# Value products in six steps, a gate product moved into the spread, fewer filler matmuls, and a re-ordered hand-over between sequences

## The chip, the cores and the metric

The kernel runs on one core of a Trainium2 chip. The metric is the device time of one execution in microseconds. The core has five engines that run their own instruction streams: TensorE (PE, matmuls), VectorE (DVE), ScalarE (ACT, with function tables that must be loaded), GpSimd (POOL), and SyncE (SP), which issues the DMAs. They are tied together by semaphores alone.

## What is computed

A decoder layer on 8 sequences (B = 8) of 256 tokens with width 128: a 64-head causal self-attention with softplus gates and sinks, a cross-attention over 1601 context rows with quantised (ternary-weight) projections, and a mixture of a shared expert and 8 routed experts. Each is followed by a residual and a layer norm.

```python
# attention 1: 4 branches x 16 heads of width 8
w = softplus(scores / sqrt(key_self)[:, :, None, :]);  w = where(causal, w, 0.0)
w = w * sigmoid(SCALE * w)
w = where(w < sinks, 0.0, w)
total = sum(w, axis=-1, keepdims=True) + sinks + 1e-06
out = einsum('bhts,bhsd->bhtd', w / total, v) + sinks / total * v_null
y = einsum('bntc,ncd->bntd', context, W_O) + W_O_bias      # mean over branches
...
# attention 2: bit_linear = RMS norm, 8-bit activations, ternary weights
scores = einsum('bhgnd,bhsd->bhgns', q, k);  attn = softmax(scores, axis=-1)
return bit_linear(layernorm(out), wo)
...
# experts: expert 0 is the shared one, 8 routed ones take their tokens
shared_out = silu(x @ wg.T) * (x @ wu.T) @ wd.T
top_id = argmax(x @ gate_w.T);  score = sigmoid(max(x @ gate_w.T))
xe = where((top_id == e)[:, None], x * score, 0.0)         # for each e
acc = acc + silu(xe @ wg.T) * (xe @ wu.T) @ wd.T
```

## The kernel before, in words

The program is written by hand: every engine's order of work is fixed in the code, and a wait on a semaphore stands wherever work of another engine is needed. It runs a pipeline over the sequences. **Stage i** (i = 0 to 7) holds attention 1 of sequence i and attention 2 of earlier sequences, and from i = 3 on the experts of sequence i − 3. After stage 7 follows a tail, with what is left of attention 2 and the experts of the last three sequences. Each stage has three parts on every engine.

1. `attention1(i)`: four groups g of four heads. PE makes the scores (L935), ACT the softplus (L680), POOL the causal mask (L552), ACT the silu (L695, one of 128x1280 for each head, after loading another function table at L687), DVE the threshold against the sinks with the row sums (L1516), and PE the value products (L1031). The experts' products are set between them: `gate_product` and `up_product` (L1093), `down` (L1120), ACT's `gate` (L722), DVE's `hidden` (L1676).
2. `between(i)`: a table of steps, `BETWEEN` (L77; `FIRST` for the first sequence), gives the order of the hand-over. In it, `av0` to `av2` are the three parts of group 3's value products, `copy` is DVE's copy of attention 1's sums out of PSUM (L1545), `nat` the transposes of it (L846), `h7`, `up7`, `up8`, `h8`, `down8` steps of the last experts, `x0` to `x7` the projections of the next sequence, `m` a unit of score maxima of attention 2 (scores L1142, maxima by DVE L1600), `s` a softmax unit, `out3` the experts' end and output.
3. The long stage, `maxima_and_softmax2`: the rest of attention 2's maxima and softmaxes (scores L1158, exponentials L754, value products L1171). `C_AT` says at which of its steps a piece of the next context is projected.

**The value products.** `values(b, g, j)` with j = 0, 1, 2 sends the products of a group in seven parts, each of them one product for each of the four heads, 28 products a group. A head's masked weights lie in five units: U1, U2, U3 use all 128 rows of keys, U0 and U4 two halves of 64 rows (r = 0 and 1) that belong to different blocks of queries. The four heads of a part have their results in four different column tiles of the array. The order is U0 r0, U4 r0 | U1, U2, U3 | U4 r1, U0 r1, and the last part waits on semaphore `av1_top`, which the first raises. A product of 32-bit numbers is two records in the trace, so that a group is 56.

**The spread.** When a sequence has been routed, `spread_inputs` (L1087) sends each expert's per-token factor to all partitions, as four broadcasts of two experts each, into the banks S[0], S[1], MISC, S[0]. DVE multiplies each by the tokens (L1667), which raises `xe`. The fourth broadcast waits for the first multiplication, as it uses its bank again. Then expert 0's gate and up products follow, waiting for all four. From stage 3 on this stands in group 1; the last three sequences do it in the tail.

**Fillers.** `keep_busy(n, bank)` (L919) sends n matmuls whose result nobody reads. From stage 3 on there are 15 of them in a stage: 3 in group 0 and 1 between the scores, 5 around `tail` (`TAIL_GAP`), 6 ahead of `route` (`ROUTE_GAP`), 1 ahead of the spread (`SPREAD_GAP`).

**The quantised output.** In group 0 of attention 1, ACT copies the transposed quantised output of attention 2 to SBUF (L736, `OQT`), after the table load and ahead of the group's four silus; PE then multiplies it by the output projection (L1202), DVE adds the residual (L1658, L1660) and norms it, and the routing follows.

## Time and profile before

| | us |
|---|---|
| median of 3 runs (range) | 1740.49 (1737.11 to 1742.57) |
| the profiled execution's own time | 1734.92 |
| its span | 1733.1 |
| stages 0, 1, 2 | 169.59, 163.02, 171.92 |
| stage 3 | 187.78 |
| stages 4, 5, 6 | 180.95, 180.94, 180.96 |
| stage 7 | 178.26 |
| tail | 295.30 |

| engine | busy, share of the span |
|---|---|
| PE | 1344.5 us, 78% |
| DVE | 1217.0 us, 70% |
| ACT | 970.9 us, 56% |
| POOL | 491.0 us, 28% |

A stage is counted from the start of its first table load on ACT to the next one's; the first begins at 24.38 us. The profiled execution took 1.8 us more than its span, and 5.6 us less than the median. Stages 4 to 6 repeat to a hundredth or two, so one of them, stage 5 (897.64 to 1078.58), can stand for them.

### The profile page before, as it was taken

The numbers are of one execution on the slowest core, as the hardware profiler recorded it, in microseconds if no ns is written. First come the engines' busy times: TensorE is split into PE (matmuls) and PEld (weight loads), VectorE is DVE, ScalarE is ACT, GpSimd is POOL, SyncE is SP. The second block draws the span as 40 slices with busy tenths as digits, with TensorE's granted clock in tenths as the row PEclk, the third lists the DMA queues.
The fourth block names the chain that finished last, engine by engine and source line by source line (L and its number), as shares of the span: only waits on it lengthen the run. The fifth ranks groups of instructions, "written<-read, shape, count | busy, mean of one in ns | idle before, by whom it ended". The sixth has DMA issues, their size and how long they took to land. (4 is left out here: it accounts for less than half of the span.)

```text
span 1733.1 us, 23959 instructions
## 1 busy us (share of the span) xinstructions
PE 1344.5 (78%) x9011; PEld 594.2 (34%) x9011; DVE 1217.0 (70%) x2230; ACT 970.9 (56%) x1505; POOL 491.0 (28%) x574
## 2 busy tenths in 40 slices
PE   3275477568888988889889988898889882787878
PEld 1023223113324542255225522462246220116157
DVE  4274287967787788798879887888878782673133
ACT  0370661065677646774777467746775672572831
POOL 6153441342404313251323242514053101000000
PEclk9966556555999899999999999999999895799999
DMA  5101200120012001200120011101120001000000
GB/s 170 58 1 35 93 15 5 74 65 1 24 58 63 1 9 68 60 13 1 63 61 24 1 49 51 49 1 35 51 60 2 8 11 40 1 1 5 1 1 7
DMA packets 35412, 57.88 MB, mean 33 GB/s; under 512 B 2984, under 2 KB 27056, under 8 KB 33376
## 3 DMA queue, kind: packets, MB, share of 16 engines
q1 hardware_dynamic: 35296, 56.35, 10.1%
q8 instruction: 71, 1.16, 0.3%
q14 instruction: 45, 0.37, 0.1%
HBM read 42.78 MB, written 13.57 MB: 33 GB/s over the span
## 5 line engine op out<-in xcount | busy, mean ns | idle before, releaser
L754 ACT ACTIVATE PRB<-SS 128x512 f32<-128x512 f32 (+1 forms) x728 | 398.3, 596 | 210.4 <-PE SS L1158 210.0
L1600 DVE TENSOR_REDUCE PRB<-ZP 128x2 f32<-128x802 f32 x296 | 292.4, 988 | 98.0 <-PE ZP L1142 97.5
L1516 DVE SCALAR_TENSOR_TENSOR PRB<-PRB,SINKS 128x320 f32<-128x320 f32 x512 | 283.6, 621 | 85.5 <-ACT PRB L695 85.2
L1158 PE MATMUL SS<-QS,KS 64*128 64x512 bf16 x780 | 237.2, 400 | 92.0 <-ACT PRB L754 52.0
L552 POOL TENSOR_SCALAR_AFFINE_SELECT PRB<-PRB 64x512 f32<-64x512 f32 x256 | 189.4, 740 | 198.5 <-ACT PRB L680 183.2
L1600 DVE TENSOR_REDUCE PRB<-ZMA 128x2 f32<-128x802 f32 x216 | 213.4, 988 | 41.8 <-PE ZMA L1142 41.1
L1171 PE MATMUL ZMA<-PRB,V 128*9 128x512 f32 (+1 forms) x1664 | 225.4, 618 | 0.7 <-ACT PRB L746 0.6
L680 ACT ACTIVATE PRB<-ZP 128x512 f32<-128x512 f32 x216 | 123.0, 615 | 63.7 <-PE ZP L935 62.2
L695 ACT ACTIVATE PRB<-PRB 128x1280 f32<-128x1280 f32 x128 | 154.3, 1261 | 2.6 <-POOL PRB L552 2.3
L1158 PEld LDWEIGHTS SS<-QS,KS 64*128 64x128 f16 x780 | 61.1, 96 | 264.4 <-ACT PRB L754 196.5
L935 PE MATMUL ZP<-QS,KS 64*64 64x256 bf16 (+1 forms) x592 | 100.0, 330 | 62.3 <-ACT PRB L680 31.0
L1142 PE MATMUL ZP<-KS,QS 64*128 64x401 f16 x592 | 127.0, 373 | 23.4 <-DVE PRB L1600 23.0
L1031 PE MATMUL ZMA<-PRB,V 64*9 64x256 f32 (+1 forms) x1792 | 141.4, 455 | 3.4 <-DVE PR L1563 3.4
L722 ACT ACTIVATE PR<-SS 128x512 f32<-128x512 f32 x72 | 42.7, 593 | 158.1 <-PE SS L1093 158.1
L545 POOL TENSOR_TENSOR LST<-LST,NHALF 128x2 f32<-128x2 f32 x24 | 16.7, 696 | 339.0 <-DVE LST L1352 339.0
L1142 PE MATMUL ZMA<-KS,QS 64*128 64x401 f16 x432 | 88.0, 367 | 16.3 <-DVE PRB L1600 16.2
L1676 DVE TENSOR_TENSOR PR<-SS,PR 128x512 f32<-128x512 f32 x72 | 49.5, 687 | 71.4 <-PE SS L1093 49.8
L846 PE MATMUL ZMA<-identF,PR 128*128 128x128 f32 x320 | 58.6, 330 | 37.5 <-DVE PR L1545 32.8
L1120 PE MATMUL MISC<-FD,PR 128*128 128x128 f32 x576 | 78.4, 280 | 0.0
L1120 PEld LDWEIGHTS MISC<-FD,PR 128*128 128x128 f32 x576 | 76.3, 195 | 4.9 <-issue 1.3
L1093 PE MATMUL SS<-XE,FG 128*128 128x256 f32 x256 | 71.5, 403 | 6.3 <-ACT PR L722 6.3
L680 ACT ACTIVATE PRB<-ZMA 128x512 f32<-128x512 f32 x104 | 63.6, 611 | 22.1 <-PE ZMA L1031 11.8
(242 smaller groups left out, 1865.2 us busy)
## 6 DMA issues: line engine op xcount, KB each, us to landing
QS<-q_scr SPq DMA_DIRECT2D x32, 384.0 KB
CIN<-in_ctx_t SPq DMA_DIRECT2D x8, 768.0 KB
q_scr<-PRB SPq DMA_DIRECT2D x8, 768.0 KB, 3.5
KS<-k_scr SPq DMA_DIRECT2D x16, 312.0 KB
k_scr<-KT SPq DMA_DIRECT2D x8, 416.0 KB, 4.5
KS<-k_scr SPq DMA_DIRECT2D x16, 208.0 KB
KS<-k_scr SPq DMA_DIRECT2D x32, 96.0 KB
KS<-k_scr SPq DMA_DIRECT2D x16, 104.0 KB
```

The costliest lines, as they stand in the source:

```text
L552: pool.affine_select(out=own, in_=own, compare_op=ALU.is_ge, fill=0.0, base=0, pattern=[[0, 2 * BR], [1, QB]], channel_multiplier=-1).then ...
L680: act.activation(dst, src, ACT.Softplus, scale=ZSCALE).then_inc(sem["zsp"], 1)
L695: act.activation(v, v, ACT.Silu, scale=GATE).then_inc(sem["gated"], 1)
L754: act.activation(PR2[0:n, u % 8, :], S[u % 2][0:n, :], ACT.Exp).then_inc(sem["sexp"], 1)
L935: return pe.matmul(Z[u % 3][rows, cols:cols + BR * QB], KS1[r, n, keys], q[:, block // 2, :, QB * (block % 2):QB * (block % 2) + QB], star ...
L1031: return pe.matmul(dst, V1[rows, v, h, :], PRB[rows, h % 8, col:col + 256].rearrange("p (b t) -> p b t", b=BR), start=(unit, r) in (("U0", ...
L1120: last = pe.matmul(MISC[:, ts(t)], HT[:, e % 2, c * T + t * P:c * T + (t + 1) * P], FD[:, e, c, :], start=(e == 0 and t == 0 and c == 0), ...
L1142: last = pe.matmul(bank2[:, r, 0:MCOLS], QS2[half(r), b % 2, n, g, ts(t)], KS2[half(r), b % 2, n, CHUNKS[c]:CHUNKS[c] + MCOLS], start=True ...
L1158: pe.matmul(bank[0:n, :], KS2[half(kv % 2), b % 2, kv // 2, n4 * P:n4 * P + n], QS2[half(kv % 2), b % 2, kv // 2, :, :].rearrange("p g t - ...
L1171: last = pe.matmul(ACC[32 * c:32 * c + DH + 1, :], V2[0:n, b % 3, n4, 4 * q + c, :], PR2[0:n, (4 * g4 + c) % 8, :], start=n4 == 0, stop=n4 ...
L1516: ins = dve.scalar_tensor_tensor(out=v, in0=v, scalar=SINKS[:, NH * br + h:NH * br + h + 1], in1=v, op0=ALU.is_ge, op1=ALU.mult)
L1600: dve.tensor_reduce(out=MPAIR.rearrange("p t (r x) c -> p t r x c", r=2)[:, t, :, 2 * n + g, c], in_=bank2[:, :, 0:MCOLS], axis=AX.X, op=A ...
```

## The change

- `values`: the parts of U0 become one, both halves of a head next to each other, then U4 r1; then U1, U2, U3; and U4 r0 by itself at the end, behind the wait (`av1_low`, which the third product part raises). There are still 28 products a group.
- `spread_inputs`: the fourth broadcast goes to S[1] and waits for the second multiplication. Expert 0's gate product, which waited for all four, waits for the first alone and stands ahead of the fourth broadcast. Its up product takes over the wait for all four.
- ACT, group 0 from stage 3 on: the copy to `OQT` stands behind the third silu, not ahead of the first.
- Fillers: `TAIL_GAP` 5 to 4, `ROUTE_GAP` 6 to 4, `SPREAD_GAP` gone; 11 a stage in place of 15.
- `BETWEEN` is in another order, with the same steps; the last step of `C_AT` is one later.

```diff
-TAIL_GAP, ROUTE_GAP, SPREAD_GAP = 5, 6, 1
+TAIL_GAP, ROUTE_GAP = 4, 4
...
-BETWEEN = ("m", "x0", "up7", "av0", "m", "h7", "av1", "x1", "m", "av2", "up8", "exp", "copy", "h8", "nat", "x1d", "norm", "down8", "x2", "m", "ctxT", "s", "ln3", "x2d", "m", "y1", "s", "x3", "s", "n1", "x3d", "m", "x4", "n2", "s", "m", "s", "s", "keys", "x4d", "s", "x5", "n3", "xb", "m", "p1", "s", "x5d", "n4", "m", "x6", "x6d", "s", "m", "x7", "x7d", "s", "m", "s", "p2", "out3")
+BETWEEN = ("x0", "m", "up7", "av0", "m", "h7", "av1", "av2", "x1", "copy", "m", "up8", "h8", "x1d", "nat", "down8", "norm", "x2", "x2d", "exp", "m", "ctxT", "x3", "s", "ln3", "m", "y1", "s", "x3d", "s", "n1", "m", "s", "n2", "s", "m", "x4", "keys", "s", "x4d", "x5", "n3", "s", "m", "p1", "s", "x5d", "xb", "out3", "m", "x6", "x6d", "s", "n4", "m", "x7", "x7d", "s", "m", "s", "p2")
...
-C_AT = {MX_EARLY + k: c for k, c in ((7, 3), (10, 4), (13, 5), (16, 6), (19, 7), (22, 8), (28, 9), (32, 10))}
+C_AT = {MX_EARLY + k: c for k, c in ((7, 3), (10, 4), (13, 5), (16, 6), (19, 7), (22, 8), (28, 9), (33, 10))}
...
                     act.preload_act_table_set("silu_and_others")
-                    if b >= 3 and g == 0:
-                        tail(b - 3, 6)
                     for n in range(4):
...
                         act.activation(v, v, ACT.Silu, scale=GATE).then_inc(sem["gated"], 1)
+                        if b >= 3 and g == 0 and n == 2:
+                            tail(b - 3, 6)
...
                         if b >= 3 and g == 1:
-                            keep_busy(SPREAD_GAP, S[0])
                             spread_inputs(b - 3)
-                            gate_product(b - 3, 0)
                             up_product(b - 3, 0)
...
                 if j == 2:
-                    pe.wait_ge(sem["av1_top"], at("av1_top", b, g + 1))
-                for part in ((("U0", 0, 0), ("U4", 0, 1)), (("U1", None, 0), ("U2", None, 0), ("U3", None, 0)),
-                             (("U4", 1, 1), ("U0", 1, 2)))[j]:
-                    for h in range(4 * g, 4 * g + 4):
-                        last = block_values(h, *part)
-                if j != 1:
-                    last.then_inc(sem[("av1_top", None, "av1")[j]], 1)
+                    pe.wait_ge(sem["av1_low"], at("av1_low", b, g + 1))
+                heads = range(4 * g, 4 * g + 4)
+                if j == 0:
+                    for h in heads:
+                        block_values(h, "U0", 0, 0)
+                        block_values(h, "U0", 1, 2)
+                    for h in heads:
+                        last = block_values(h, "U4", 1, 1)
+                    last.then_inc(sem["av1_low"], 1)
+                elif j == 1:
+                    for unit in ("U1", "U2", "U3"):
+                        for h in heads:
+                            block_values(h, unit, None, 0)
+                else:
+                    for h in heads:
+                        last = block_values(h, "U4", 0, 1)
+                    last.then_inc(sem["av1"], 1)
...
-                                 start=(unit, r) in (("U0", 0), ("U4", 0), ("U1", None), ("U3", None)),
-                                 stop=block < 2 or unit in ("U2", "U0"), skip_group_check=True)
+                                 start=unit in ("U0", "U1"), stop=block < 2 or (unit, r) in (("U3", None), ("U4", 0)),
+                                 skip_group_check=True)
...
                 for k in range(4):
                     if k == 3:
-                        pe.wait_ge(sem["xe"], at("xe", b, 1))
+                        gate_product(b, 0)
+                        pe.wait_ge(sem["xe"], at("xe", b, 2))
...
-                            last = pe.matmul((S[0], S[1], MISC, S[0])[k][:, c:c + P],
+                            last = pe.matmul((S[0], S[1], MISC, S[1])[k][:, c:c + P],
...
-                    pe.wait_ge(sem["xe"], at("xe", b, 4))
+                    pe.wait_ge(sem["xe"], at("xe", b, 1))
                 product(b, e, FG, S[0], "g")
...
             def up_product(b, e):
                 if e:
                     pe.wait_ge(sem["hT"], at("hT", b, e))
+                else:
+                    pe.wait_ge(sem["xe"], at("xe", b, 4))
```

Engine PE, the spread in group 1 of stage 5, before. SS are the banks S[0] and S[1], CR the per-token factors, FG and FU the gate and up weights, X2T the tokens; the last row is the value products of group 0.

```order
L919 MATMUL SS<-WQA,WKA 128x512
L1087 MATMUL SS<-identF,CR 128x128 x8
L1087 MATMUL MISC<-identF,CR 128x128 x4
L1087 MATMUL SS<-identF,CR 128x128 x4
L1093 MATMUL SS<-X2T,FG 128x256 x2
L1093 MATMUL SS<-X2T,FU 128x256 x2
L1031 MATMUL ZMA<-PRB,V 9x4x64 x28
```

The same place after:

```order
L1096 MATMUL SS<-identF,CR 128x128 x8
L1096 MATMUL MISC<-identF,CR 128x128 x4
L1102 MATMUL SS<-X2T,FG 128x256 x2
L1096 MATMUL SS<-identF,CR 128x128 x4
L1102 MATMUL SS<-X2T,FU 128x256 x2
L1039 MATMUL ZMA<-PRB,V 9x4x64 x28
```

The filler is gone and the gate product (L1102, FG) stands ahead of the fourth broadcast.

Engine PE, the start of `between(5)`, before. The first row is `down` of expert 6; then `nat` of group 2 (L846, PR); L1142 are scores for the maxima `m`; L846 with XIN is `x0`; L1031 are the parts of group 3's value products; L867 and L868 are `x1`; the last two rows are `up8`'s step.

```order
L1120 MATMUL MISC<-FD,PR 128x128 x4
L846 MATMUL ZMA<-identF,PR 128x128 x8
L1142 MATMUL ZP<-KS,QS 128x401 x2
L846 MATMUL ZMA<-identF,XIN 128x128 x2
...
L1031 MATMUL ZMA<-PRB,V 9x4x64 x8
L1142 MATMUL ZP<-KS,QS 128x401 x2
L1031 MATMUL ZMA<-PRB,V 9x4x64 x12
L867 MATMUL ZMA<-XT,WKA 128x256
L868 MATMUL ZMA<-XT,WKB 128x256
L1142 MATMUL ZP<-KS,QS 128x401 x2
L1031 MATMUL ZMA<-PRB,V 9x4x64 x8
L1093 MATMUL SS<-XE,FG 128x256 x2
```

The same place after:

```order
L1132 MATMUL MISC<-FD,PR 128x128 x4
L846 MATMUL ZMA<-identF,PR 128x128 x8
L846 MATMUL ZMA<-identF,XIN 128x128 x2
L1154 MATMUL ZP<-KS,QS 128x401 x2
...
L1039 MATMUL ZMA<-PRB,V 9x4x64 x12
L1154 MATMUL ZP<-KS,QS 128x401 x2
L1039 MATMUL ZMA<-PRB,V 9x4x64 x16
L867 MATMUL ZMA<-XT,WKA 128x256
L868 MATMUL ZMA<-XT,WKB 128x256
L1154 MATMUL ZP<-KS,QS 128x401 x2
L1102 MATMUL SS<-XE,FG 128x256 x2
```

The last part of the value products (4 of the 16) no longer stands behind `x1` and a unit of scores, and `x0` stands ahead of the first unit.

Engine ACT, group 0 of stage 3 (and alike up to stage 7), before and after:

```order
L687 ACT_TABLE_LOAD
L736 ACTIVATE OQT<-MISC 128x256
L695 ACTIVATE PRB<-PRB 128x1280 x4
L730 ACTIVATE X2T<-MISC 128x256
L701 ACT_TABLE_LOAD
```

```order
L687 ACT_TABLE_LOAD
L693 ACTIVATE PRB<-PRB 128x1280 x3
L736 ACTIVATE OQT<-MISC 128x256
L693 ACTIVATE PRB<-PRB 128x1280
L730 ACTIVATE X2T<-MISC 128x256
L701 ACT_TABLE_LOAD
```

The copy L736 stands behind three of the four silus.

## Rows read from the trace of the kernel before

**Rows 1.** The page: busy times of the engines, and PE's clock over 40 slices.
```profile
PE 1344.5 (78%) x9011; PEld 594.2 (34%) x9011; DVE 1217.0 (70%) x2230; ACT 970.9 (56%) x1505; POOL 491.0 (28%) x574
...
PEclk9966556555999899999999999999999895799999
```

**Rows 2.** Stages: us, busy PE PEld DVE ACT POOL, clock, DMA, GB/s.
```profile
528.91:716.69 187.78, 165.43 (x1139) 75.14 (x1138) 151.45 (x275) 121.12 (x194) 59.82 (x71) 0.95 0.11 34
...
897.64:1078.58 180.94, 159.32 (x1139) 72.35 (x1138) 151.06 (x275) 120.68 (x195) 59.67 (x71) 0.98 0.12 36
```

**Rows 3.** Timeline of DVE, stage 5: start, us, line, tiles, [idle <-releaser].
```profile
909.78 0.42 DVE L1658 TENSOR_TENSOR RES<-SS,OST 128x256 f32<-128x256 f32 x1 [1.67 <-PE SS L1202]
...
926.87 0.69 DVE L1667 TENSOR_TENSOR XE<-SS,X2T 128x512 f32<-128x512 f32 x1 [0.45 <-PE SS L1087]
...
928.66 0.69 DVE L1667 TENSOR_TENSOR XE<-SS,X2T 128x512 f32<-128x512 f32 x1 [0.20 <-PE SS L1087]
...
946.35 0.67 DVE L1676 TENSOR_TENSOR PR<-SS,PR 128x512 f32<-128x512 f32 x1
```

**Rows 4.** Timeline of PE, stage 5.
```profile
922.28 1.64 PE L919 MATMUL SS<-WQA,WKA 128*128 128x512 f32 x2
923.72 3.12 PE L1087 MATMUL SS<-identF,CR 128*128 128x128 f32 x16
...
927.56 1.06 PE L1087 MATMUL SS<-identF,CR 128*128 128x128 f32 x8
929.40 1.13 PE L1093 MATMUL SS<-X2T,FG 128*128 128x256 f32 x4 [0.78 <-DVE XE L1667]
930.37 1.03 PE L1093 MATMUL SS<-X2T,FU 128*128 128x256 f32 x4
931.33 3.44 PE L1031 MATMUL ZMA<-PRB,V 64*9 64x256 f32 x56
...
947.08 1.13 PE L1093 MATMUL SS<-XE,FU 128*128 128x256 f32 x4
```

**Rows 5.** Timelines of ACT and POOL, stage 5.
```profile
909.02 0.38 ACT L736 ACTIVATE OQT<-MISC 128x256 bf16<-128x256 bf16 x1 [3.78 <-PE MISC L846]
909.30 4.74 ACT L695 ACTIVATE PRB<-PRB 128x1280 f32<-128x1280 f32 x4
...
934.83 0.60 ACT L680 ACTIVATE PRB<-ZMA 128x512 f32<-128x512 f32 x1 [2.36 <-PE ZMA L1031]
...
904.86 4.54 POOL L552 TENSOR_SCALAR_AFFINE_SELECT PRB<-PRB 64x512 f32<-64x512 f32 x6
```

**Rows 6.** PE in a hundredth of 3 us: 64-row scores, then 64-row value products.
```profile
899.92:899.95 0.03, 0.02 (x2) 1.00 0.00 0
...
931.33:931.36 0.03, 0.03 (x4) 1.00 0.00 0
```

**Rows 7.** PE's clock in three stretches: stage 5's spread, stage 3, and its place in stage 4.
```profile
922.75:926.16 3.41, 3.41 (x14) 0.50 0.10 26
567.86:581.50 13.64, 13.54 (x50) 0.50 0.01 2
754.00:767.60 13.60, 12.66 (x105) 1.00 0.00 1
```

**Rows 8.** Timelines of the hand-over: PE and DVE in stages 5, 2 and 0.
```profile
979.57 0.62 PE L1031 MATMUL ZMA<-PRB,V 64*9 64x256 f32 x8
...
428.70 1.05 PE L1031 MATMUL ZMA<-PRB,V 64*9 64x256 f32 x16
...
429.82 1.23 DVE L1545 COPY PR<-ZMA 128x1024 f32<-128x1024 f32 x1
...
138.33 3.75 PE L1031 MATMUL ZMA<-PRB,V 128*9 128x256 f32 x40
```

**Rows 9.** Timeline of DVE in the tail, the last sequence's spread.
```profile
1661.85 0.69 DVE L1667 TENSOR_TENSOR XE<-SS,X2T 128x512 f32<-128x512 f32 x1 [0.20 <-PE SS L1087]
1662.46 0.61 DVE L1635 BATCH_NORM_STATS2 BN<-ON 128x6 f32<-128x128 f32 x2
```

More of the change, by code:

```diff
@@ L104 @@
     z=NZ, zsp=NZ, masked=NH, top_masked=NH, gated=NH, thr=NH,
-    av1=4, av1_top=4, av1_sb=4, nat1=8, nat1_read=4, ctxT_ps=2, ctxT_sb=2, y1=1,
+    av1=4, av1_low=4, av1_sb=4, nat1=8, nat1_read=4, ctxT_ps=2, ctxT_sb=2, y1=1,
     ln1_var=1, ln1_rstd=1, x1=1,
@@ L1107, in up_product @@
                     pe.wait_ge(sem["hT"], at("hT", b, e))
+                else:
+                    pe.wait_ge(sem["xe"], at("xe", b, 4))
                 product(b, e, FU, S[1], "up")
             def gate_up(b, e):
-                gate_product(b, e)
+                if e:
+                    gate_product(b, e)
                 up_product(b, e)
@@ L1667, in spread_inputs @@
                     dve.tensor_tensor(XE[:, 2 * k:2 * k + 2, :],
-                                      (S[0], S[1], MISC, S[0])[k][:].rearrange("p (e t) -> p e t", e=2),
+                                      (S[0], S[1], MISC, S[1])[k][:].rearrange("p (e t) -> p e t", e=2),
                                       X2T[:].unsqueeze(1).to_broadcast([P, 2, T]), ALU.mult).then_inc(sem["xe"], 1)
```

## The prediction, made before the changed kernel ran

> **What bounds the kernel now.** I read the page first. PE is busy for 78% of the span and DVE for 70% [rows 1], so that no engine is full and the time is set by chains between engines. Section 2 of the page shows PE's clock: 0.9 to 1.0 from the middle of the run on (2.4 GHz), near 0.5 (1.2 GHz) early and once more late. The windows by stage say where the time lies. Stage 5 takes 180.94 us, and 4 and 6 the same to 0.02 (the table of times above); stage 3 takes 187.78 for the same work [rows 2]. The three windows of PE tell why: in stage 3 the clock was 0.50 for 13.64 us, while the same place in stage 4 ran at 1.00 [rows 7].
>
> Then the timelines of stage 5. DVE reads the output product at 909.78 [rows 3] and from there on it has no gap but small ones in the spread, 0.45 us ahead of the second multiplication and 0.20 ahead of the fourth. `hidden(1)` at 946.35 ends that run, and PE's up product of expert 2 starts the moment it is done, at 947.08 [rows 4]. From there on the chain passes through PE, ACT's gate and DVE's `hidden` by turns, until `between`. So a microsecond that DVE loses ahead of 946.35 is a microsecond of the stage, and what PE or ACT alone gain in groups 0 and 1 is not. The reader should see in these rows that most of the change is laid where DVE is the limit, and only the value products of groups 2 and 3 and `between` where PE is.
>
> **Value products.** Seven parts took 3.44 us [rows 4], one alone 0.62 [rows 8]: a part more costs (3.44 − 0.62) / 6 = 0.47. The change sends U0's two halves together: products of 64 rows each, on different halves of the array and into different banks. Do they overlap? In a hundredth or so of a microsecond two of the 64-row score matmuls are open at once, and four value products, those of the four column tiles [rows 6]; eight at once occur nowhere in this kernel. I take it that they overlap as the scores do, which saves 0.45 a group at the full clock and 0.9 at the half; the bounds are 0 and 0.5 (1.0 at the half). In groups 0 and 1 this gain meets a DVE that is full: ACT's softplus of group 2 at 934.83 waited 2.36 us for the values [rows 5] and comes earlier, but DVE has work until 946 without them. Group 2 lies on the path: −0.45 in each of the stages 3 to 7. Group 3 is in `between`.
>
> **The spread.** The filler at 922.28 held PE to 923.72 [rows 4]; without it the first broadcast starts some 0.75 earlier (bounds 0 and 0.9, as the routing factors come from elsewhere). The gate product in front of the fourth broadcast takes 0.97 (930.37 − 929.40) at the full clock and twice that at the half. The clock was 0.50 from 922.75 to 926.16 [rows 7], that is in the first broadcasts; the third and fourth ran at full. If the stretch ends where it did, the fourth comes +0.2 later; if it shifts behind the gate product, about +0.7. The second multiplication, on which the fourth broadcast now waits, starts at 926.87, well ahead, so that this wait costs nothing. DVE's fourth multiplication (928.66, waited 0.20 [rows 3]) goes with the broadcast and lies on the path. PE gains behind it: the gate product no longer waits 0.78 for it and is out of the way, so values of group 0 come up to 0.8 earlier, which only ACT sees.
>
> **The copy behind three silus.** POOL's masks run from 904.86 on for 4.54 us, one head's behind the other, and a silu takes 4.74 / 4 = 1.19 [rows 5]. Silus that follow the masks from 905.4 or so on are three by about 909.2 (an estimate), and the copy was at 909.02: +0.15 for the copy and what hangs on it (L1202, L1658, the start of DVE's full run). Bounds 0 and one silu of 1.2. With it the third silu is done earlier, which gives DVE thresholds sooner, but DVE already waits there for the output product and not for silus. Two fillers fewer ahead of the routing move the token copy to about 1.1 earlier; it isn't on DVE's path. Together with the spread I take **+0.5 a stage**, bounds 0 and +1.0.
>
> **The hand-over.** In stage 5 the last value part (979.57 [rows 8]) stood behind `x1` and a unit of maxima. Now it follows the third part at once, and is half as long (one part, 0.47 less). The copy out of PSUM and the transposes come forward, `out3` too, so that the long stage starts up to 0.5 sooner on DVE; against that `x3`, two steps of matmuls ahead of `y1`, gives back 0.35 to 0.5. I take **−0.5 a stage**, bounds −1.5 and +0.6. No step and no instruction is added or dropped. The long stage itself is unchanged, but for one context piece one step later, which I cost at nothing, as the piece lies beside maxima; if it doesn't, a few tenths.
>
> **Early stages and tail.** Stage 0: values of group 3 took 3.75 for five parts at the low clock [rows 8], nothing beside them, so −0.75. Stage 1, at the low clock: four groups, of which I take one as exposed, −0.6 (bounds −3 and 0). Stage 2: the last parts (428.70) end where DVE's copy starts, at 429.82 [rows 8]: half of 1.05, and 0.4 for `x1` and the unit no longer in front, −0.9. In the tail three spreads change. PE's gate product moves ahead and its up product ends where it did, so two are neutral; in the last sequence's, DVE's multiplication at 1661.85 is followed by the norm at 1662.46 [rows 9] without a gap, so that the 0.97 in front of it passes on in part: +0.35 (bounds 0 and 1).
>
> **The sum.** Per steady stage +0.5 − 0.45 − 0.5 = −0.45, times five −2.25. With −0.75 − 0.6 − 0.9 + 0.35 that is −4.15. The profiled execution of 1734.9 would become 1730.8. It lies 5.6 under the median of the runs; against that median of 1740.5 the forecast is 1736.3, so **1736**. About 0.3%, or 5.2 us, is what a measurement of this kernel can tell from no change: faster means under 1735.3, slower over 1745.7.
>
> **Rivals.**
> *A. The forecast*, −4.2. With the terms' bounds its own range is 1731 to 1741. For it: five stages that repeat to 0.02 us, and a path that is read end to end. Chance 0.45.
>
> *B. Eight products don't run at once.* Then U0's halves go one after the other and nothing is saved: 5 × 0.9 in the steady stages (groups 2 and 3) and some 2 in the early ones come back, −4.2 + 6.5 = +2.3, **1743**. For it: no row with eight. Against it: the pairs of scores. Chance 0.12.
>
> *C. The clock falls in more stages: slower.* This one ends on the other side. In stage 3, at 567.86, PE was at 0.50 for 13.64 us, which made the stage 187.78 − 180.95 = 6.8 us longer [rows 2, 7]. The place is group 2 of attention 1, where PE waits on the others between short bursts. Four fillers less in groups 0 and 1 and earlier value products leave PE longer idle ahead of it. It decides when PE's clock is at 0.50 at the start of group 2 and has not recovered by the up product of expert 2. One stage more: +2.6, 1743; two: 13.6 − 4.2 = +9.4, **1750**. For it: stages 3 and 4 differ only in what ran before them, so the balance is fine, and the clock falls in the spread of stage 5 even with its filler. Against it: stages 4 to 6 show no second fall, and the gaps that go are gaps in front of a waiting engine. Chance 0.17.
> The Trainium skill's page "TensorE: Matmul & The Clock Gate", section "Why this matters for your kernels", advises keeping TensorE continuously busy and leaving no idle gaps between bursts, or the clock drops. By that rule taking out fillers is wrong and the time is C's; by the rows 4 to 5 of 15 fillers may have been spare, and the sum is A's. The trace agrees with the rule in stage 3 and doesn't decide how many fillers it takes.
>
> *D. The low stretch of stage 3 goes.* The same balance tipped the other way, since group 1 is packed closer: −6.8 on top of, or rather with, part of the −4.2 (stage 3 saves its own part once), −11, **1729 to 1730**. Chance 0.20: the stretch is in one stage of five.
>
> *E. The change does nothing in the steady stages*, since DVE's chain from 909.78 to 946.35 gives back what group 2 and the hand-over gain (ACT's table loads and the softmax units fix the rest). Only the early stages count: −2.25 + 0.35 = −1.9, **1738 to 1739**. Chance 0.06.
>
> **How the numbers follow.** The forecast is A's. The range: D's times must be in (0.20), C's pair of stages may be out (0.17): 1726 to 1746. Faster by over 0.3%: D's 0.20 and half of A, as its centre is within a microsecond of the bound, 0.22: 0.42. Slower: C's larger part 0.14 and a third of B, 0.04: 0.18. Within 0.3%: the rest, 0.23 of A, 0.08 of B, 0.03 of C and 0.06 of E: 0.40.
>
> **What would show it.** In the profile after: stages 4 to 6 at 180.5 each; a group's value products in 3.0 us (3.4 if B holds), with eight of them open at once; DVE's fourth multiplication 0.2 to 0.7 later against the stage's start; the start of the value part that closes group 3 about 1.5 to 2 us earlier against DVE's copy; stage 3 at 187 (181 by D); the clock rows of group 2 in all five stages at 1.00 but one. I'm wrong in the main if a steady stage changes by over 1.5 us either way: then a wait that I hold for spare (the copy to `OQT`, `x3` ahead of `y1`, the exponentials behind the hand-over) is on the path, or one that I hold for the path is not.

## The result: slower by 1.56%

| | us |
|---|---|
| before, median of 4 runs | 1738.8 (1736.7 to 1742.6) |
| after, median of 4 runs | 1766.1 (1762.2 to 1770.8) |
| ratio, 95% interval | 1.0156 (1.0124 to 1.0188) |
| span of the profiled execution | 1733.1 → 1764.6 |

The page of the kernel after, its lines on the engines and on PE's clock over 40 slices, answers to [rows 1]:

```profile
PE 1345.8 (76%) x8971; PEld 600.1 (34%) x8971; DVE 1223.1 (69%) x2230; ACT 974.5 (55%) x1505; POOL 491.7 (28%) x574
...
PEclk9966556556997999889897989799988996799999
```

PE has 40 records fewer (20 fillers of two records each), and yet is busy for 1.3 us longer. From the fifteenth to the thirty-first slice the clock of before was 9 throughout; now it dips to 7 or 8 again and again. The windows by stage (us, then busy PE, PEld, DVE, ACT, POOL, clock, DMA share, GB/s):

```profile
24.38:192.53 168.15, 77.28 (x491) 37.03 (x490) 80.83 (x181) 58.76 (x76) 65.86 (x72) 0.78 0.12 42
192.53:354.30 161.77, 100.34 (x605) 38.83 (x605) 124.52 (x210) 59.26 (x77) 52.36 (x64) 0.57 0.14 45
354.30:522.20 167.90, 129.19 (x925) 43.74 (x924) 127.29 (x216) 115.87 (x184) 56.96 (x66) 0.81 0.11 35
522.20:714.81 192.61, 167.33 (x1131) 75.82 (x1130) 152.49 (x275) 121.47 (x194) 59.84 (x71) 0.89 0.11 34
714.81:906.04 191.23, 165.80 (x1131) 75.24 (x1130) 152.44 (x275) 121.46 (x194) 59.81 (x71) 0.90 0.10 34
906.04:1097.21 191.17, 165.80 (x1131) 75.18 (x1130) 152.41 (x275) 121.46 (x194) 59.81 (x71) 0.90 0.11 34
```

Stages 0 to 2 are shorter by 1.4, 1.3 and 4.0 us. Stage 3 is longer by 4.8, and stages 4 to 6 by 10.2 to 10.3 us each, at a clock of 0.90 where it was 0.98 [rows 2]. Stage 7 and the tail together take 476.25 against 473.56, +2.7. The sum is the whole difference of the spans, 31.5. So nearly all of the loss is the same 10 us in stages 4, 5 and 6, and about half as much in stage 3. Where in a stage it is, PE's windows of stage 5 show (us, busy, clock, DMA share, GB/s), against [rows 7]:

```profile
913.18:916.59 3.41, 3.41 (x5) 0.50 0.75 135
926.83:937.07 10.24, 8.61 (x43) 0.50 0.16 49
943.90:947.31 3.41, 1.14 (x14) 1.00 0.00 0
947.31:960.96 13.65, 13.53 (x50) 0.50 0.01 2
1036.05:1046.29 10.24, 9.72 (x46) 0.50 0.26 91
```

Before, stage 5 was at 0.50 in the spread, for 3.41 us, and once in its long stage. Now it is there in group 0 (913.18), in the spread for three times as long, in group 2 (947.31) for 13.65 us, and in the long stage for 10.24. The stretch in group 2 is the one that only stage 3 had before, 39 us into it; now every stage from stage 3 on has it, 41 to 43 us into it. In the 3.41 us ahead of it PE is busy for 1.14. The timeline of PE tells what is in them:

```profile
932.51 3.78 PE L1096 MATMUL SS<-identF,CR 128*128 128x128 f32 x16 [1.63 <-DVE CR L1722]
936.08 1.52 PE L1096 MATMUL MISC<-identF,CR 128*128 128x128 f32 x8
937.45 1.03 PE L1102 MATMUL SS<-X2T,FG 128*128 128x256 f32 x4
...
940.15 1.13 PE L1102 MATMUL SS<-X2T,FU 128*128 128x256 f32 x4 [0.78 <-DVE XE L1679]
941.21 3.03 PE L1039 MATMUL ZMA<-PRB,V 64*9 64x256 f32 x56
944.96 0.41 PE L935 MATMUL ZMA<-QS,KS 64*64 64x256 bf16 x4 [0.72 <-ACT PRB L680]
945.45 0.39 PE L935 MATMUL ZP<-QS,KS 64*128 64x256 bf16 x2
947.43 1.11 PE L846 MATMUL ZMA<-identF,PR 128*128 128x128 f32 x4 [1.59 <-DVE PR L1557]
...
952.25 2.07 PE L1102 MATMUL SS<-XE,FG 128*128 128x256 f32 x4
...
965.53 1.03 PE L1102 MATMUL SS<-XE,FG 128*128 128x256 f32 x4
```

The value products take 3.03 us where they took 3.44 [rows 4], as forecast. But what follows them is idle: 0.72 us for the softplus, as before, and 1.59 for DVE's copy of group 0's sums, where the same wait was 0.32 before:

```profile
936.68 0.66 PE L846 MATMUL ZMA<-identF,PR 128*128 128x128 f32 x4 [0.32 <-DVE PR L1545]
```

From the transposes at 947.43 on the matmuls take up to twice their time, until 960.96: the gate product of expert 1 took 2.07 us, where such a product takes 1.03 to 1.13. Counted from the stage's start, the first broadcast is 0.4 us later than before (26.5 against 26.1) and the gate product of expert 3 8.2 later (965.53 − 906.04 = 59.5, against 948.94 − 897.64 = 51.3).

DVE's copies of a group's sums (L1545, now L1557) mark the stage off. Those of groups 0, 1 and 2 in stage 5, and `hidden` of expert 8 (L1676, now L1688), before and after:

```profile
935.41 1.21 DVE L1545 COPY PR<-ZMA 128x1024 f32<-128x1024 f32 x1
952.71 1.21 DVE L1545 COPY PR<-ZMA 128x1024 f32<-128x1024 f32 x1
970.01 1.21 DVE L1545 COPY PR<-ZMA 128x1024 f32<-128x1024 f32 x1
982.64 0.69 DVE L1676 TENSOR_TENSOR PR<-SS,PR 128x512 f32<-128x512 f32 x1 [0.72 <-PE SS L1093]
```
```profile
946.16 1.21 DVE L1557 COPY PR<-ZMA 128x1024 f32<-128x1024 f32 x1
968.87 1.22 DVE L1557 COPY PR<-ZMA 128x1024 f32<-128x1024 f32 x1
985.77 1.22 DVE L1557 COPY PR<-ZMA 128x1024 f32<-128x1024 f32 x1
998.03 0.69 DVE L1688 TENSOR_TENSOR PR<-SS,PR 128x512 f32<-128x512 f32 x1 [0.98 <-PE SS L1102]
```

| piece of stage 5 | before, us | after, us | change |
|---|---|---|---|
| start to the copy of group 0 | 37.77 | 40.12 | +2.35 |
| to the copy of group 1 (holds the stretch in group 2) | 17.30 | 22.71 | +5.41 |
| to the copy of group 2 | 17.30 | 16.90 | −0.40 |
| to `hidden` of expert 8 (in the hand-over) | 12.63 | 12.26 | −0.37 |
| to the end of the stage (holds the stretch in the long stage) | 95.94 | 99.18 | +3.24 |

The stretch in group 2 is thus about half of the 10.2 us, and the two gains of the change are there beside it.

### The profile page after: what moved, and what is told of

Same layout as the page of the kernel before. It is cut to its first block and busy times, and to the rows that moved or that the text cites. A ratio compares the mean times of both kernels' runs of the same rounds, so it can differ in the third digit from the quotient of the medians.

```text
span 1764.6 us, 23879 instructions
## 1 busy us (share of the span) xinstructions
PE 1345.8 (76%) x8971; PEld 600.1 (34%) x8971; DVE 1223.1 (69%) x2230; ACT 974.5 (55%) x1505; POOL 491.7 (28%) x574
## 5 line engine op out<-in xcount | busy, mean ns | idle before, releaser
L1528 DVE SCALAR_TENSOR_TENSOR PRB<-PRB,SINKS 128x320 f32<-128x320 f32 x512 | 289.0, 631 | 88.4 <-ACT PRB L693 88.1
L552 POOL TENSOR_SCALAR_AFFINE_SELECT PRB<-PRB 64x512 f32<-64x512 f32 x256 | 187.8, 734 | 232.7 <-ACT PRB L680 217.4
L1612 DVE TENSOR_REDUCE PRB<-ZMA 128x2 f32<-128x802 f32 x216 | 213.4, 988 | 51.6 <-PE ZMA L1154 51.3
L935 PE MATMUL ZP<-QS,KS 64*64 64x256 bf16 (+1 forms) x592 | 109.2, 361 | 64.8 <-ACT PRB L680 34.9
L1039 PE MATMUL ZMA<-PRB,V 64*9 64x256 f32 (+1 forms) x1792 | 120.9, 449 | 3.8 <-DVE PR L1575 3.8
L1688 DVE TENSOR_TENSOR PR<-SS,PR 128x512 f32<-128x512 f32 x72 | 49.6, 688 | 83.5 <-PE SS L1102 47.3
L846 PE MATMUL ZMA<-identF,PR 128*128 128x128 f32 x320 | 61.3, 340 | 43.9 <-DVE PR L1557 38.0
L1102 PE MATMUL SS<-XE,FG 128*128 128x256 f32 x256 | 77.6, 431 | 6.3 <-ACT PR L722 6.3
L1132 PE MATMUL MISC<-FD,PR 128*128 128x128 f32 x576 | 82.0, 289 | 0.0
L935 PEld LDWEIGHTS ZP<-QS,KS 64*64 64x64 f16 (+1 forms) x592 | 31.7, 115 | 139.1 <-ACT PRB L680 92.8
```

What stands on the lines that cost most here:

```text
L552: pool.affine_select(out=own, in_=own, compare_op=ALU.is_ge, fill=0.0, base=0, pattern=[[0, 2 * BR], [1, QB]], channel_multiplier=-1).then ...
L935: return pe.matmul(Z[u % 3][rows, cols:cols + BR * QB], KS1[r, n, keys], q[:, block // 2, :, QB * (block % 2):QB * (block % 2) + QB], star ...
L1039: return pe.matmul(dst, V1[rows, v, h, :], PRB[rows, h % 8, col:col + 256].rearrange("p (b t) -> p b t", b=BR), start=unit in ("U0", "U1") ...
L1132: last = pe.matmul(MISC[:, ts(t)], HT[:, e % 2, c * T + t * P:c * T + (t + 1) * P], FD[:, e, c, :], start=(e == 0 and t == 0 and c == 0), ...
L1528: ins = dve.scalar_tensor_tensor(out=v, in0=v, scalar=SINKS[:, NH * br + h:NH * br + h + 1], in1=v, op0=ALU.is_ge, op1=ALU.mult)
L1612: dve.tensor_reduce(out=MPAIR.rearrange("p t (r x) c -> p t r x c", r=2)[:, t, :, 2 * n + g, c], in_=bank2[:, :, 0:MCOLS], axis=AX.X, op=A ...
```

## Experiments

Each kernel is measured against the kernel before on the same chip. There were several sessions, on three chips, in which the kernel before had medians of 1737.1 to 1742.0 us, so that kernels of different sessions are better compared by their ratios. The code lines are the whole difference where a diff is shown. "Back" and "alone" refer to the parts in the diff ahead. In the table, stages 4, 5 and 6 are those of the profiled execution, by their windows.

| kernel | median us | ratio (95%) | stages 4, 5, 6 |
|---|---|---|---|
| fillers alone | 1752.9 | 1.0078 (1.0039 to 1.0117) | 186.5, 180.9, 186.0 |
| spread alone | 1775.8 | 1.0218 (1.0173 to 1.0264) | 189.4, 190.6, 191.9 |
| values alone | 1768.9 | 1.0166 (1.0121 to 1.0210) | 188.8, 191.2, 191.2 |
| hand-over alone | 1753.8 | 1.0076 (1.0046 to 1.0105) | 186.8, 184.3, 184.3 |
| copy alone | 1750.2 | 1.0037 (1.0018 to 1.0056) | 182.5, 182.6, 189.4 |
| after, fillers back | 1761.6 | 1.0147 (1.0091 to 1.0202) | 187.8, 187.7, 187.7 |
| after + 2 in group 2 | 1737.9 | 0.9996 (0.9976 to 1.0017) | 185.5, 183.0, 184.5 |
| after, fillers back, + 2 in group 2 | 1735.7 | 0.9977 (0.9958 to 0.9997) | 184.2, 184.3, 184.3 |
| before + 2 in group 2 | 1756.1 | 1.0104 (1.0059 to 1.0149) | 188.0, 185.5, 189.6 |
| before + 2 in group 2 of stage 3 only | 1741.9 | 0.9997 (0.9964 to 1.0030) | 182.4, 189.4, 187.7 |
| after + 2 in group 0 | 1776.2 | 1.0189 (1.0172 to 1.0207) | 193.0, 188.5, 192.0 |
| as three rows up, + 2 more | 1744.1 | 1.0015 (0.9999 to 1.0032) | 185.2, 184.5, 185.5 |
| spread alone + 2 in group 2 | 1758.1 | 1.0112 (1.0071 to 1.0153) | 188.1, 185.5, 189.6 |
| values and hand-over + 2 in group 2 | 1738.0 | 0.9990 (0.9970 to 1.0010) | 184.0, 184.3, 184.3 |
| after + 1 in group 2 | 1749.5 | see below | 184.3, 184.3, 185.4 |

"As three rows up" is the kernel of 1735.7: all fillers back and two in group 2.

### The parts alone

**Fillers alone.**

```diff
-TAIL_GAP, ROUTE_GAP, SPREAD_GAP = 5, 6, 1
+TAIL_GAP, ROUTE_GAP, SPREAD_GAP = 4, 4, 0
```

> The kernel before with 11 fillers a stage in place of 15 (5 to 4, 6 to 4, 1 to 0), all else as before. Theory F (the fillers held the clock; without the four of them PE's clock falls to 0.5 ahead of and in group 2): about +25 us, steady stages near 190. Theory S (the fillers are spare, and the spread with its gate product or the shorter value products open the gap ahead of group 2): within 3 us of before. My own prediction had cost this edit at nothing or a small gain.

**Spread alone**: the diff's lines in `spread_inputs`, `gate_product` and `up_product`, with the filler ahead of it kept.

> The kernel before with the spread alone changed: fourth broadcast in S[1], expert 0's gate product in front of it; the filler ahead of it stays. Theory S: slow, about +25 us, as the gate product's 1 us is taken from the end of the run of products and DVE's copy and the transposes of group 2 come later against it. Theory F: +0.2 to +1 us in a steady stage, that is +1 to +5.

**Values alone**: the new `values` and `block_values`.

> The kernel before with the value products in six steps, all else as before. If U0's halves overlap: a group's 56 records in 3.0 us in place of 3.44, the early stages 2 to 5 us shorter in sum, steady stages 0 to 0.9 shorter each: -3 to -8. If PE's 0.45 us less ahead of group 2 is enough to let the clock fall there: +20 or more.

**Hand-over alone**: the new `BETWEEN` and `C_AT`.

> The kernel before with the new order of the hand-over table and the context piece one step later, all else as before. Theory H (the 10.24 us of clock 0.5 at 130 us into a stage after the change, against 3.41 before, come from the new hand-over): that stretch appears here, +2 to +3 us a steady stage, about +10 in all. Theories F and S: -0.5 a stage, -2 to -4 in all.

**Copy alone**: the `OQT` copy behind the third silu.

> The kernel before with only the copy to OQT moved behind three silus. By its own price +0.15 us a stage, +1 in all. If the clock of a stage hangs on where PE's work comes to lie, however small the shift, this too may tip it: +10 to +20, with new low stretches 5 to 7 or 25 us into a stage.

Every part makes the kernel slower by itself, from 8 to 37 us by the medians (105 in sum), and the five together cost 27, less than the spread alone. That rules out each theory that names one culprit (F, S and H alike): costs that belonged to the edits would add up. The fillers' own +14 is neither F's 25 nor S's nothing. Even moving one copy, priced at 0.15 us a stage, costs 8 us. In its profile stages 4 and 5 take 182.5 and stage 6, the same code, 189.4. By the clock rows of these five profiles, a low stretch of 10.24 or 13.65 us in group 2 stands in stages 4 to 6 of the spread and of the values alone, in stages 4 and 6 of the fillers, in stage 6 of the copy and in none of the hand-over, which has more short ones in its hand-over and long stage instead.

### Fillers back, and fillers where PE idles

**After, fillers back** puts the four fillers of a stage where they were.

> The changed kernel with its four fillers a stage put back (5, 6 and 1), so that every other part of the change stands. If the fillers are the cause: back to 1735 to 1745. If the clock falls because of the gap that the spread and the shorter value products leave ahead of group 2, which alone already made the kernel 37 and 30 us slower: still 1760 to 1780, with the low stretch some 41 us into each steady stage.

**Two in group 2** adds this, in front of the transposes that waited 1.59 us:

```diff
+                        if b >= 3 and g == 2 and n == 5:
+                            keep_busy(2, S[0])
                         if g >= 2 and n in NAT_AT:
                             rows_of_heads(b, g - 2, NAT_AT[n])
```

It was added to the kernel after, to the kernel after with its fillers back, and to the kernel before. Theory G is that the idle time in front of these transposes lets the clock fall, theory W that the waits themselves are what is lost:

> The changed kernel with two fillers added in group 2 of attention 1, right ahead of the transposes of group 0, where PE was idle for 1.59 us (11 + 2 fillers a stage). Theory G (the idle time there is what lets the clock fall for 13.65 us): the stretch at 41 us is gone, steady stages about 6 us shorter than 191, some 1735 to 1745 in all. Theory W (the time is lost in waits that the new order makes, the clock is only a by-product): no gain, 1766 or some us more.

> The changed kernel with all 15 fillers back and the same two in group 2. Theory G: the low stretches in groups 0 to 2 are gone but for the one of the spread, and the early stages keep the gain of 6 us: 1725 to 1735, the fastest so far. Theory W: not faster than with the fillers put back alone.

> The kernel before with the same two fillers in group 2. Theory G: its stage 3 loses the low stretch of 13.64 us (-6.8), the others stay at 181 to 182: 1730 to 1738, and the runs scatter less, as executions differ in how many stages fall. Theory W: +0 to +5, as two fillers of 0.9 us stand in front of PE's work.

The kernel after, with and without its four fillers and with and without the two in group 2, makes a table of two by two. Putting four fillers back takes 4 us off (1766.1 to 1761.6, intervals overlapping, so none is shown). Adding two matmuls whose result nobody reads takes 28 us off (1766.1 to 1737.9) in the one case and 26 (1761.6 to 1735.7) in the other. Theory W is out: time lost in waits can't come back by work put in front of them. The timeline and the window of PE in stage 5 of the kernel with 11 + 2 fillers:

```profile
932.58 0.41 PE L935 MATMUL ZMA<-QS,KS 64*64 64x256 bf16 x4 [0.72 <-ACT PRB L680]
933.39 1.98 PE L919 MATMUL SS<-WQA,WKA 128*128 128x512 f32 x4
935.21 0.60 PE L846 MATMUL ZMA<-identF,PR 128*128 128x128 f32 x4
...
937.96 1.13 PE L1105 MATMUL SS<-XE,FG 128*128 128x256 f32 x4
```
```profile
935.00:948.65 13.65, 13.65 (x123) 1.00 0.01 2
```

The fillers' 1.98 us lie in the gap, the clock stays at 1.00, the gate product takes 1.13 us, and 123 records get through in the time that 50 took. The stages are 6 to 8 us shorter than 191. Part of that is in the long stage, where the low stretch is shorter in two of the three. The kernel with all fillers back and the two in group 2 is the fastest of all that ran: 0.9977 of before, an interval that ends just under 1. That gain is less than the 0.3% which the prediction set as the least that can be told, and it is the best of fifteen tries.

The kernel before took the same two fillers badly: +18 us by the ratio, where theory G had it at 1730 to 1738. It has no stretch in group 2 in any stage, but new ones elsewhere in every stage. Its windows of PE in stage 5, in group 0 and in the spread:

```profile
913.04:916.45 3.41, 3.41 (x5) 0.51 0.89 153
930.11:936.94 6.83, 6.75 (x28) 0.50 0.14 39
```

So theory G is right on the place in the kernel after, and wrong as a rule for the whole stage: a stage of this kernel has four or five places where the clock can fall (group 0, the spread, group 2, the long stage twice), and a filler in one changes what happens at the others.

### Place or shift?

**Two in group 2 of stage 3 only**, in the kernel before (`b == 3` in the condition above): from stage 4 on it is the code of before.

> The kernel before with the two fillers in group 2 in stage 3 alone; the code of stages 4 to 7 is that of before. Theory P (stages 4 to 6 of before run in a pattern of the clock that holds only as long as nothing ahead of them shifts; the same code falls into another one after a shift): stages 4 to 7 differ from 180.94 in some executions, by 3 to 7 us each. Theory L (the cost is local: the fillers cost where they stand): stage 3 is at 181 to 190, stages 4 to 7 stay at 180.9 each, the total within -7 to +2 of before.

**Two in group 0**, in the kernel after:

```diff
-TAIL_GAP, ROUTE_GAP = 4, 4
+TAIL_GAP, ROUTE_GAP = 6, 4
```

> The changed kernel with two more fillers a stage, but in group 0, ahead of the transposes of the quantised output (TAIL_GAP 6), not in group 2: as many fillers as in the changed kernel with the two in group 2, which took 1738. Theory G (the place decides: the gap ahead of group 2): stays at 1755 to 1770 with the stretch at 41 us. Theory P (any shift can do it): anywhere from 1735 to 1770.

The first kernel's median is that of before. Two of its ten executions took 1754 and 1759, and the profile is that of the former: stage 5, unchanged code that took 180.94 in the profile of before, took 189.40, and stage 6 187.74.

```profile
894.77:1084.17 189.40, 167.09 (x1139) 75.79 (x1138) 151.49 (x275) 121.16 (x194) 59.82 (x71) 0.94 0.11 34
```

The cause of the long one is again the clock in group 2, in PE's window of that stage:

```profile
935.33:948.98 13.65, 13.51 (x50) 0.50 0.01 2
```

So the same code can run either way, as theory P has it. That the two fillers tipped it isn't shown: of the kernel before, one execution among the 25 of the same session took 1761, and each other session has one of 1750 to 1756.

The second kernel has as many fillers as the one of 1737.9, in another place, and takes 1776.2, a ratio of 1.0189 against 0.9996, and more than either theory had. The wait in group 2 is there again, and the stretch behind it:

```profile
950.55 0.66 PE L846 MATMUL ZMA<-identF,PR 128*128 128x128 f32 x4 [1.59 <-DVE PR L1558]
```
```profile
951.27:961.51 10.24, 10.24 (x39) 0.50 0.01 2
```

Both theories hold a part. The 17 profiles have five such stages each, 3 to 7. Counted by the idle time of PE in front of the transposes of group 0, in group 2, the low stretch stands there in:

| idle time, us | kernels | stages with the stretch |
|---|---|---|
| none, filled | seven with two fillers there (one of them in stage 3 only) | 0 of 31 |
| 0.32 | before (and its stages 4 to 7 with the fillers in stage 3), fillers, copy, hand-over alone | 10 of 24 |
| 0.53 | after + 1 in group 2 (next experiment) | 1 of 5 |
| 0.73 | values alone | 4 of 5 |
| 1.18 | spread alone | 5 of 5 |
| 1.59 | after, with its fillers back, with 2 in group 0 | 15 of 15 |

So the place decides at both ends, as theory G has it: the clock never fell there with the gap filled, and always with 1.18 us or more. In between the same gap went either way, as with 0.32 us in before itself (stage 3 has the stretch, 4 to 7 haven't). What tips it there may be a small shift, as with the copy alone, but no run separates that from the scatter between executions.

**One in group 2** of the kernel after shows this in a single program.

> The changed kernel with one filler in group 2 in place of two. PE idles 1.59 us there and a filler takes 0.9, so that half of the gap stays. If half the gap is still too much: 1755 to 1770 with the stretch at 41 us. If one is enough: 1735 to 1742.

Its ten executions took 1730.1, 1732.6, 1734.1, 1734.9, 1737.7, and then, with nothing between, 1761.3, 1769.4, 1769.6, 1770.2, 1772.2 us. The mean granted clock is 0.872 to 0.879 in the five quick ones and 0.846 to 0.855 in the others. A comparison of the lower five alone with before gives 0.9970 (0.9951 to 0.9988); it isn't used, since the two groups are what is to be seen. The profiled execution is one of the quick ones and holds both cases. Stages 5 and 7, each from the filler in group 2 on, timeline and window:

```profile
927.29 1.12 PE L919 MATMUL SS<-WQA,WKA 128*128 128x512 f32 x2
928.94 0.66 PE L846 MATMUL ZMA<-identF,PR 128*128 128x128 f32 x4 [0.53 <-DVE PR L1560]
...
1296.84 1.12 PE L919 MATMUL SS<-WQA,WKA 128*128 128x512 f32 x2
1298.50 1.12 PE L846 MATMUL ZMA<-identF,PR 128*128 128x128 f32 x4 [0.53 <-DVE PR L1560]
```
```profile
928.60:942.25 13.65, 13.31 (x118) 1.00 0.01 2
1298.27:1311.92 13.65, 13.42 (x49) 0.50 0.00 1
```

The same rows and the same gap of 0.53 us stand directly ahead; one stage goes on at 1.00 with 118 records in 13.65 us, the other at 0.50 with 49. Further ahead they differ: stage 7 alone had 3.41 us at 0.50 in its group 0, its stretch in the spread began 1.0 us earlier in the stage, and the filler came 0.14 us earlier.

### What the parts cost when the clock holds in group 2

**Spread alone + 2 in group 2**, and **values and hand-over + 2 in group 2**:

> The kernel before with the changed spread (37 us slower by itself) and the two fillers ahead of the transposes in group 2. Theory G (the low stretch 40 to 54 us into a stage is what makes the spread's edit dear): 1740 to 1752, without that stretch. If the wait for the second multiplication or the gate product in front of the broadcast is dear by itself: still over 1765.

> The kernel before with the six-step value products, the new hand-over and the two fillers in group 2; spread, copy and 15 fillers as before. If the parts that I priced as gains (-1.0 a steady stage, -2.3 in the early ones) are gains once the clock holds in group 2: 1725 to 1736, as fast as or faster than with the whole change and the same fillers (1735.7). If the spread and the copy are what holds the pattern there: 1745 to 1760.

The spread's edit, the dearest alone, costs a stage nothing here. Stages 4 to 6 of this kernel and of before with the same fillers are 188.05, 185.49, 189.58 and 188.04, 185.49, 189.58 us, with the same low stretches, and the medians are 1758.1 and 1756.1 (both theories of the expectation missed that figure). So the 37 us were the clock's. The edit's own delay is there all the same, and is swallowed later. DVE's fourth multiplication and its first reduction L1494 (L1497) behind group 0, in stage 5 of before + 2 (it starts at 906.35) and of the spread + 2 (904.39):

```profile
939.68 0.69 DVE L1669 TENSOR_TENSOR XE<-SS,X2T 128x512 f32<-128x512 f32 x1 [0.20 <-PE SS L1089]
952.91 1.07 DVE L1494 TENSOR_REDUCE CST<-CSQ 128x7 f32<-128x896 f32 x1
```
```profile
938.58 0.69 DVE L1672 TENSOR_TENSOR XE<-SS,X2T 128x512 f32<-128x512 f32 x1 [1.06 <-PE SS L1089]
950.95 1.07 DVE L1497 TENSOR_REDUCE CST<-CSQ 128x7 f32<-128x896 f32 x1
```

The multiplication comes 0.86 us later in the stage (34.19 against 33.33), the reduction at 46.56 in both. Half a microsecond of it went where DVE had waited 0.35 us for PE's transposes in the one and not in the other, the rest just ahead of the reduction. Those transposes stand behind the two fillers, so that this shows the edit free only where they stand.

The stages of the two kernels with values and hand-over, without the spread and the copy and with both, agree as well, 184.25 against 184.29 in stage 5, again with the same low stretches.

### More of the same

**Two more fillers**, one between the scores of group 0 (`(0, 7): 1` in `STEADY_SCORES`) and one more ahead of the spread:

> The changed kernel with all fillers back, the two in group 2, one more between the scores of group 0 and one more ahead of the spread, against the two low stretches that are left there (6.83 us each at 5.6 and 26 us into a stage). If both go: steady stages at 180 to 181 in place of 184.3, about 1720. If they stay or move: 1735, or 2 to 4 us more for the fillers' own time.

The stretch in group 0 went, those in the long stage came, and the ratio to before rose from 0.9977 to 1.0015. Filling by looking at the stretches that were left didn't pay here.

## Why the prediction was wrong, by its own steps

**Value products: right in size, not in worth.** A group took 3.03 us for the 3.0 forecast, and eight products are open at once; this window of the kernel after answers to [rows 6], and rival B is out.

```profile
941.30:941.33 0.03, 0.03 (x8) 1.00 0.00 0
```

Group 2's share was forecast at −0.45 a stage: between DVE's copies of groups 1 and 2 it measured −0.40 (16.90 against 17.30), at the full clock on both sides, and the same two figures stand in stage 5 of "after, fillers back, + 2 in group 2" and of "before + 2 in group 2". Of the early stages, 0 to 2 took 498.5 us on average over the nine profiles with the six-step products and 502.7 over the eight without (single executions scatter by 2 to 3 us), −4.2 for a forecast of −2.25. But eight of the nine have other parts of the change too; the values alone gave 500.8. That a whole steady stage is shorter for it isn't shown by any run: none of them has the clock pattern of before beside the new products. The nearest is stage 3 of the kernel with values, hand-over and two fillers, 181.95 us, against 180.95 in a stage of before.

**The spread and the copy: the sign right, the sizes too low, the path wrong.** In the kernel after, DVE's fourth multiplication came 2.3 us later in the stage than before (33.4 against 31.0).

```profile
939.40 0.69 DVE L1679 TENSOR_TENSOR XE<-SS,X2T 128x512 f32<-128x512 f32 x1 [1.06 <-PE SS L1096]
```

Most of that isn't the moved gate product: the output product was read 0.84 later (12.98 against 12.14, for the +0.15 I gave the copy), with the clock at 0.50 in group 0, and the first multiplication already stood 2.3 later (30.40 against 28.10). Where the spread's edit ran with the same clock pattern, it delayed the fourth multiplication by 0.86, for my 0.2 to 0.7, and DVE's chain behind it took all of that up. So I had it on the path, and at least beside the two fillers it wasn't.

**The hand-over: right at the copy, a fifth of it left behind it.** The transposes of group 2 stand at the head of the hand-over in both kernels. DVE's copy of group 3's sums came 9.41 us after them before (980.69 − 971.28 in stage 5) and 7.71 after (994.75 − 987.04), 1.7 earlier. (The 1.5 to 2 of the forecast was for the start of the last value part against that copy, which is another measure.) Of these 1.7, 0.37 are left at the next `hidden`, of expert 8, which waited 0.98 us for PE where it had waited 0.72; I gave the whole hand-over −0.5 a stage. The rows of the kernel after, PE and DVE:

```profile
987.04 1.09 PE L846 MATMUL ZMA<-identF,PR 128*128 128x128 f32 x8 [1.08 <-DVE PR L1557]
```
```profile
994.75 1.23 DVE L1557 COPY PR<-ZMA 128x1024 f32<-128x1024 f32 x1 [0.39 <-PE ZMA L1039]
```

**The step that failed** is the pricing of what is not on the path: fillers "spare", PE's shorter value products "which only ACT sees", the gate product "out of the way". The last two widen the gap. PE's wait for DVE's copy in group 2 grew by 1.27 us, from 0.32 to 1.59: the value products are 0.41 shorter (3.44 to 3.03), and they start 1.48 later in the stage where DVE's fourth multiplication is 2.34 later, which is the gate product out of the way, 0.86. I priced that idle time at nothing. It took the stretch in group 2 from one stage of five (in before) to all five. Its price is the clock behind it, 13.65 us at 0.50, which made the piece of stage 5 that holds it 5.4 us longer; with the gap filled the same piece took 17.0 us (933.89 to 950.89 in the kernel after with its fillers back and the two in group 2), not 22.7. I priced the long stage at nothing as well. There the clock was at 0.50 for 10.24 us where it had been for 3.41: from ACT's copy L711 to the end of the stage 81.4 us (from 1015.80), and 77.8 (from 997.82) for the same code in that other kernel, which has no low stretch there.

**Rival C** was the mechanism: the place (group 2) and the cause (PE idle ahead of it), with a price of 6.8 us a stage for 5.4 measured. It had 0.17 and two stages. The second mistake is in that "two". I treated the five steady stages as five draws. In before and after alike stages 4 to 6 repeat to a few hundredths, so that a pattern, once there, was in all of them (in others, as the fillers or the copy alone, it wasn't). Four more stages would have been 1740.5 − 4.2 + 4 × 6.8 = 1763.5. That this lies within 3 us of the result is in part luck: group 2 accounts for about 5.4 in each of four stages, and the rest comes from stretches in group 0, the spread and the long stage, which C didn't have.
The rule of the Trainium skill that I set beside C (page "TensorE: Matmul & The Clock Gate", section "Why this matters for your kernels": keep the engine busy, leave no long idle gaps between bursts) pointed the right way. The page names gaps longer than any in front of this fall, where the longest was 1.59 us and PE was busy for 1.14 of 3.41; here the measurement decides, and the shorter gaps were enough.
I also took the pattern of before for its normal state. The same fillers in the kernel before, and each part alone, speak against that: of the fifteen variants above only one has a stage of 180.9 among its stages 4 to 6, and that once.

**The tail** (+0.35 forecast): stage 7 and tail together +2.7; stage 7 has the stretch in group 2 too, so its own part can't be read.

**What stays open.** What exactly decides the fall at a given gap isn't settled: with idle times of 0.32 to 0.73 us it went either way, and two stages with the same rows directly ahead parted. The low stretches of group 0, the spread and the long stage were never tried by themselves, and they are about half of the loss of a stage; that they cost it is read from the rows, not tested. The four fillers' worth of 4 us in the kernel after lies within the noise.

## What to carry to other kernels

Before giving idle time of TensorE a price of nothing, look at what the clock did behind each gap: here a gap of 1.6 us off the path cost 5.4 us of its stage, and two useless matmuls in it gave 28 us back over the kernel. When stages repeat, a clock pattern can repeat with them: price it times all stages too, not only for one or two. And where a part alone costs far more than its own work, and the parts don't add up, compare with the clock held in place by a filler pair before judging the part: the edit that cost 37 us alone changed no stage then. A single execution doesn't settle such a comparison, as one program can run with either pattern.

## What was not expected of the hardware

- One program fell into two groups of times 24 us apart (1730 to 1738 and 1761 to 1772 us) on the same chip, at a mean granted clock of 0.87 to 0.88 and of 0.85 to 0.86.
- Identical code took 180.94 us in stage 5 of one kernel and 189.40 in that of another, which differed in two matmuls two stages earlier. In the latter, most executions were as quick as those of the former.
- The clock stayed at 0.50 for 13.65 us in group 2 although PE was busy for 13.53 of them: the stretch ends long after the gap that precedes it.
